# Adding tokens and residual through PSUM: ScalarE begins the banks of the second layer and of the attention

### Which function is being tuned?

```python
xn = layernorm(x)
# attention without softmax, so it folds into one 256x256 matrix and one row per batch element
a   = einsum('bthd,bshd->bhts', q, k);  ctx = einsum('bhts,bshd->bthd', a, v)
att = groupnorm_over_tokens(ctx) @ out_w.T + out_b
# ffn: nine paths, each token takes the one with the highest score
x_mixed   = three_tap_mix(xn)
h         = einsum('bsd,pdm->bspm', x_mixed, W1) + b1
stacked   = einsum('bspm,pmd->bspd', h, W2) + b2
scores    = tanh(x_mixed @ Wo1 + bo1) @ Wo2 + bo2
collapsed = stacked at argmax(scores)
out = x + att + layernorm(xn + collapsed) * gamma + beta
```

### What does the change do?

Before, VectorE added xn to the second layer's result, and x and the attention's result to the sum; the attention's row came in by a seventh matmul per half, split into a high and a low part on 65 partitions. After, ScalarE copies xn into the second layer's bank for pairs 1 to 3 ahead of the matmuls (`begin_ffn`), and x into the attention's bank for all pairs (`begin_attention`); the matmuls accumulate onto that. VectorE adds the row to x beforehand (`add_row`), takes moments straight from the bank, and makes one `combine` per half. Banks and all four lists are changed with it. Parts of the diff:

```diff
-        ps_attn = [bank[2 + p % 2] for p in range(PAIRS)]
-        ps_attn_end = bank[5]
+        ps_attn = [bank[6 - p % 2] for p in range(PAIRS)]
+        ps_attn_end = bank[0]
...
+            def begin_ffn(p):
+                if p < 2:
+                    act.wait_ge(xn_even_ready, PAIRS - 1)
+                    act.wait_ge(xn_odd_ready, PAIRS + 1)
+                    act.wait_ge(masked, max(n for n, h in enumerate(ps_h) if h is ps_ffn[p]) + 1)
+                else:
+                    act.wait_ge(z_ready, p - 1)
+                nc.scalar.activation(halves(ps_ffn[p]), xn[:, pair(p), 0:D], ACT.Copy).then_inc(ffn_begun, 1)
+
+            def begin_attention(p):
+                if p < 2:
+                    act.wait_ge(masked, max(n for n, h in enumerate(ps_h) if h is ps_attn[p]) + 1)
+                elif p == 2:
+                    act.wait_ge(out_ready, 1)
+                act.wait_ge(x_row_ready, p + 1)
+                if p < PAIRS - 1:
+                    nc.scalar.activation(halves(ps_attn[p]), x_sb[:, pair(p), :], ACT.Copy).then_inc(attn_begun, 1)
+                else:
+                    act.wait_ge(z_ready, PAIRS - 1)
+                    nc.scalar.activation(attn_half(p, 0), x_sb[:, 2 * p, :], ACT.Copy).then_inc(attn_begun, 1)
+                    act.wait_ge(out_ready, 2)
+                    nc.scalar.activation(attn_half(p, 1), x_sb[:, 2 * p + 1, :], ACT.Copy).then_inc(attn_begun, 1)
...  ScalarE's list, end
             choices(1)
             hidden_high(3)
             hidden_high(4)
-            bias(7)
             bias(8)
             bias(9)
+            turned_map()
             hidden_high(5)
             hidden_high(6)
             hidden_high(7)
             hidden_high(8)
-            turned_map()
+            begin_ffn(1)
+            output_matrix()
+            begin_ffn(2)
+            begin_attention(0)
             hidden_high(9)
-            output_matrix()
+            begin_ffn(3)
+            begin_attention(1)
+            begin_attention(2)
+            begin_attention(3)
...  VectorE
-                link(nc.vector.tensor_tensor(attn_row[:, :], ps_row[0:ROW_PARTS, 0:D], row_bias[:, :], ALU.add))
-                link(nc.vector.tensor_copy(row_parts[:, :], attn_row[:, :]))
-                nc.vector.tensor_tensor(row_parts[32:33, :], attn_row[32:33, :], row_parts[32:33, :].bitcast(F32),
-                                        ALU.subtract).then_inc(attn_row_ready, 1)
+                nc.vector.tensor_tensor(attn_row[:, :], ps_row[:, 0:D], row_bias[:, :],
+                                        ALU.add).then_inc(attn_row_ready, 1)
+
+            def add_row(p):
...
+                nc.vector.tensor_tensor(x_sb[:, pair(p), :], x_sb[:, pair(p), :],
+                                        attn_row[:, :].rearrange("p (o d) -> p o d", o=1).to_broadcast([P, 2, D]),
+                                        ALU.add).then_inc(x_row_ready, 1)
...  z_rows
-                nc.vector.tensor_tensor(z[:, p % 2, :, :], halves(ps_ffn[p]), xn[:, pair(p), 0:D],
-                                        ALU.add).then_inc(z_ready, 1)
-                dve.wait_ge(z_ready, p + 1)
+                if p == 0:
+                    link(nc.vector.tensor_tensor(z[:, 0, :, :], halves(ps_ffn[0]), xn[:, pair(0), 0:D], ALU.add))
                 for t in range(2):
-                    last = nc.vector.bn_stats(z_stats[:, 2 * p + t, :], z[:, p % 2, t, :])
+                    last = nc.vector.bn_stats(z_stats[:, 2 * p + t, :], z_half(p, t))
...  z_moments
+                if p >= 2:
+                    dve.wait_ge(out_ready, p - 1)
                 for t in range(2):
-                    last = nc.vector.scalar_tensor_tensor(z[:, p % 2, t, :], z[:, p % 2, t, :],
+                    last = nc.vector.scalar_tensor_tensor(z[:, p % 2, t, :], z_half(p, t),
                                                           z_mv[:, 2 * p + t, 0:1], gamma, ALU.subtract, ALU.mult)
-                after["u", p] = done(last)
+                last.then_inc(z_ready, 1)
+
+            def combine_half(p, t):
+                dve.wait_ge(z_ready, p + 1)
+                dve.wait_ge(z_rstd_ready, p + 1)
+                dve.wait_ge(attn_ready, 2 * p + t + 1 if p == PAIRS - 1 else 2 * (p + 1))
+                dve.nop(nofuse=True)
+                return nc.vector.scalar_tensor_tensor(out_sb[:, 2 * p + t, :], z[:, p % 2, t, :],
+                                                      z_rstd[:, 2 * p + t:2 * p + t + 1], attn_half(p, t),
+                                                      ALU.mult, ALU.add)
...  VectorE's list, end
             mask(6)
             mask(7)
             head_variance()
+            mask(8)
+            w2_last_low()
+            group_norm()
             path_rows(1)
-            group_norm()
-            mask(8)
-            mask(9)
             z_rows(0)
             attention_row()
+            add_row(0)
+            matrix_low()
             z_moments(0)
-            matrix_low()
+            mask(9)
             z_rows(1)
+            combine(0)
             z_moments(1)
-            combine(0)
-            combine(1)
-            add_attention(0)
+            add_row(1)
+            add_row(2)
+            add_row(3)
             z_rows(2)
             z_moments(2)
+            z_rows(3)
+            combine(1)
+            z_moments(3)
             combine(2)
-            z_rows(3)
-            add_attention(1)
-            z_moments(3)
-            add_attention(2)
-            combine(3)
-            add_attention_half(3, 0)
-            add_attention_half(3, 1)
+            combine_end(0)
+            combine_end(1)
...  TensorE: attention
-                          for c in range(DC)], ended=False)
-                mm(ps, row_ones[:, :], row_parts[:, :], start=False, stop=True)\
+                          for c in range(DC)], started=True)\
                     .then_inc(attn_ready, 1)
...  TensorE's list, middle and end
             hidden_split(5)
+            quadratic_form()
             means()
+            scores(1)
             hidden_split(6)
-            quadratic_form()
-            scores(1)
+            hidden_split(7)
+            maps()
+            route(1)
             head_average()
-            hidden_split(7)
-            route(1)
             hidden_split(8)
-            maps()
             head_spread()
             hidden_split(9)
             ffn(0, 0)
             ffn(0, 1)
             output_row()
+            output_map()
             ffn(1, 0)
-            output_map()
             ffn(1, 1)
             attention(0, 0)
             attention(0, 1)
```

More of the change, by code:

```diff
@@ L23 @@
 SPLIT_ROWS = 65
-ROW_PARTS = 65
 WARM = 19
@@ L38, in columns @@
     late = places([("feature_rank", NJ), ("rank", E), ("bo2", E), ("wo2", E),
-                   ("part_rows", 1), ("rows", 2 * D), ("b2", D), ("head_mask", P), ("head_mean", P), ("beta", D), ("out_b", D),
+                   ("rows", 2 * D), ("b2", D), ("head_mask", P), ("head_mean", P), ("beta", D), ("out_b", D),
                    ("gamma", D)])
@@ L90, in block_kernel @@
         ident_bf = sb("ident_bf", [P, P], BF16)
-        row_bias = sb("row_bias", [ROW_PARTS, D])
+        row_bias = sb("row_bias", [P, D])
         minus_half = sb("minus_half", [P, 1])
@@ L101, in block_kernel @@
             part(early_sb, early_at, n) for n in ("ident", "bq", "gnw", "gnb", "tap", "b1", "bo1")]
-        feature_rank, rank, bo2, wo2, part_rows, rows, b2, head_mask, head_mean, beta, out_b, gamma = [
+        feature_rank, rank, bo2, wo2, rows, b2, head_mask, head_mean, beta, out_b, gamma = [
             part(late_sb, late_at, n) for n in (
-                "feature_rank", "rank", "bo2", "wo2", "part_rows", "rows", "b2", "head_mask",
+                "feature_rank", "rank", "bo2", "wo2", "rows", "b2", "head_mask",
                 "head_mean", "beta", "out_b", "gamma")]
@@ L171, in block_kernel @@
         attn_lo = sb("attn_lo", [P, DC, D], F32R)
-        attn_row = sb("attn_row", [ROW_PARTS, D])
-        row_parts = sb("row_parts", [ROW_PARTS, D], F32R)
-        row_ones = sb("row_ones", [ROW_PARTS, P], F32R)
+        attn_row = sb("attn_row", [P, D])
         bank = [ctx.enter_context(nc.psum_tensor(f"ps_bank{i}", [P, 512], F32)) for i in range(8)]
@@ L210, in block_kernel @@
              "center_ready", "xm_ready", "prep_ready")]
+        ffn_begun, attn_begun, x_row_ready = [sem(n) for n in ("ffn_begun", "attn_begun", "x_row_ready")]
         (xm_hi_ready, xm_lo_ready, w1_hi_ready, w1_lo_ready, w2_hi_ready, w2_lo_ready, w2_last_ready, path_bias_ready,
@@ L251, in attn_half @@
         def attn_half(p, t):
-            ps = ps_attn_end if (p, t) == (PAIRS - 1, 1) else ps_attn[p]
+            ps = ps_attn_end if (p, t) == (PAIRS - 1, 0) else ps_attn[p]
             return ps[:, D * t:D * (t + 1)]
@@ L487, in _ @@
             attention_high(0)
+            token_rows()
             router(0)
             mixed_high(0)
```

(102 more changed lines are left out.)

### Where does the old version spend its time?

One profiled execution on the slowest core, in us unless ns is written; L12 is line 12 of the kernel. 1 busy time (PEld: TensorE's weight loads), 2 busy tenths in 40 slices (PEclk: granted clock), 3 DMA queues, 4 the chain that ended last, 5 costly groups with the idle time before them and its releaser, 6 DMA issues.

```text
span 68.3 us, 1175 instructions; the slowest of 8 cores (67.5 to 68.3 us)
## 1 busy us (share of the span) xinstructions
PE 63.4 (93%) x388; PEld 52.7 (77%) x388; DVE 54.1 (79%) x162; ACT 32.9 (48%) x58; POOL 27.2 (40%) x33
## 2 busy tenths in 40 slices
PE   3999998999999999999999999999999999999900
PEld 1333686898889874599889787999999999999900
DVE  4437886998999939966777998689967999899960
ACT  0430399769769599696991493995030000000000
POOL 3104779900000039216392079299399400500400
PEclk9999999999999999999999999999999999999999
DMA  0495599999920000000000000000000002200444
GB/s 0 133 317 202 70 365 410 270 293 297 279 107 3 0 0 10 0 0 0 0 5 0 0 0 10 0 0 0 0 0 0 0 10 73 81 5 0 154 163 145
DMA packets 3014, 5.80 MB, mean 85 GB/s; under 512 B 432, under 2 KB 2480, under 8 KB 2880
## 3 DMA queue, kind: packets, MB, share of 16 engines
q1 hardware_dynamic: 2400, 5.13, 24.0%
q10 hardware_dynamic: 576, 0.52, 2.2%
q0 software_dynamic: 32, 0.07, 0.3%
HBM read 4.68 MB, written 1.05 MB: 84 GB/s over the span
## 4 chain that ended last, share of the span: by engine, by line
PE 76%; DVE 6%; DMA 6%; POOL 4%; issue 3%; DVEq 1%; POOLq 0%
PE ps_bank L921 24%; PE ps_bank L997 13%; DMA x_sb<-x 6%; PE ps_bank L1093 5%; PE ps_bank L978 4%; PE ps_bank L958 4%; PE ps_bank L981 3%; PE ps_bank L984 3%; PE ps_bank L928 3%; PE ps_bank L1011 2%; DVE x_stats L538 2%; POOL x_rstd L284 2%; POOL xn L292 2%; PE ps_bank L946 2%; PE ps_bank L1041 1%
## 5 line engine op out<-in xcount | busy, mean ns | idle before, releaser
L306 POOL TENSOR_TENSOR hm_lo<-hm,hm_hi 128x512 fp32r<-128x512 f32 (+1 forms) x10 | 12.7, 1284 | 9.5 <-ACT hm_hi L419 9.4
L997 PE MATMUL ps_bank<-xm,w_sb 128*128 128x256 f32 x40 | 9.6, 381 | 0.0
L921 PE MATMUL ps_bank<-w_hi,hm_hi 128*128 128x256 f32 x32 | 9.4, 295 | 0.0
L921 PE MATMUL ps_bank<-w_hi,hm_lo 128*128 128x256 f32 x32 | 9.0, 280 | 0.0
L921 PE MATMUL ps_bank<-w_lo,hm_hi 128*128 128x256 f32 x32 | 9.0, 280 | 0.0
L1162 PE MATMUL ps_bank<-warm 128*128 128x512 bf16 x19 | 6.9, 548 | 1.2 <-DVE warm L809 1.2
L631 DVE SCALAR_TENSOR_TENSOR hm<-chosen,late_sb,ps_bank 128x512 f32<-128x512 bf16 (+1 forms) x10 | 7.0, 741 | 1.3 <-ACT chosen L387 1.1
L997 PEld LDWEIGHTS ps_bank<-xm,w_sb 128*128 128x128 f32 x40 | 7.2, 190 | 0.8
L321 POOL TENSOR_TENSOR z_rstd<-z_var,minus_half 128x2 f32<-128x2 f32 x4 | 3.4, 856 | 9.8 <-DVE z_var L777 9.8
L311 POOL TENSOR_TENSOR w_lo<-w_sb,w_hi 128x256 fp32r<-128x256 f32 x4 | 2.8, 726 | 11.3 <-ACT w_last L407 11.3
L394 ACT ACTIVATE ps_bank<-ps_bank,early_sb 128x512 f32<-128x512 f32 (+1 forms) x10 | 6.2, 654 | 1.2 <-PE ps_bank L984 1.2
(11 more groups left out here) (141 smaller groups left out, 148.5 us busy)
## 6 DMA issues: line engine op xcount, KB each, us to landing
w_sb<-w SPq DMA_DIRECT2D x2, 640.0 KB, 8.4
attn_w_sb<-attn_w SPq DMA_DIRECT2D x1, 1280.0 KB, 7.7
late_sb<-late SPq DMA_DIRECT2D x1, 896.0 KB, 10.4
out<-x_sb SPq DMA_DIRECT2D x3, 256.0 KB, 2.2
x_sb<-x ACTq DMA_DIRECT2D x4, 128.0 KB, 4.7
x_sb<-x SPq DMA_DIRECT2D x4, 128.0 KB, 4.5
out<-x_sb SPq DMA_DIRECT2D x2, 128.0 KB, 1.8
early_sb<-early POOLq DMA_DIRECT2D x1, 73.0 KB, 4.5
```

What stands on the lines that cost most here:

```text
L306: nc.gpsimd.tensor_tensor(hm_lo[g][0:r, j, :], hm[0:r, j, :], hm_hi[g][0:r, j, :].bitcast(F32), ALU.subtract).then_inc(hm_lo_ready, 1)
L921: last = mm(ps, a, r, start=(i == 0 and not started), stop=(i == len(todo) - 1 and ended))
L997: last = mm(ps_h[n][:, toks], w1_sb[:, c, chunk(j)], xm[:, c, GT * g + PT * first:GT * g + PT * (first + pairs)], start=(c == 0), stop=(c ...
```

### What were the times without the change?

| | |
|---|---|
| median of 3 runs | 70.26 us (70.15 to 77.74) |
| profiled execution: time, span of the slowest core | 70.09 us, 68.3 us |
| granted TensorE clock | 0.99 to 1.0 of full speed on every core |
| PE busy | 63.4 us (93%), 388 matmuls |
| DVE (VectorE) busy | 54.1 us (79%) |
| ACT (ScalarE) busy | 32.9 us (48%) |
| POOL (GpSimd) busy | 27.2 us (40%) |
| chain that ended last | PE 76%, DVE 6%, DMA 6%, POOL 4%, issue 3% |

### What happened to the run time?

The kernel now needs 5.0% more time.

The changed kernel takes 74.34 us (median) against 70.28 us beside it; the ratio is 1.050 (95% interval 1.044 to 1.056). Medians here are over all executions, while ratios leave out the slow ones, in which the cores of one die were granted less clock or the time was over 1.5% above the fastest (79.11 us is the longest). It is slower, as forecast, but by about two and a half times what was forecast (5.0% against 2.0%), and outside the range.

A forecast was written before the change was run, and what follows sets the result against it. TensorE bounds the kernel from 12 to about 65 us, then VectorE's additions and the last store; waits of 2.4 us less 0.24 end ffn(3) about 1.9 us later, the tail saves 0.5: 71.7 us, range 70.1 to 72.8.

The forecast's parts named there:

- three waits of TensorE: Ahead of ffn(0,0), attention(0,0) and ffn(2): waits the prediction thought would not stay covered, together 2.4 us.
- the second and third wait: TensorE ahead of attention(0,0), 0.85 us idle, and ahead of ffn(2), about 0.45 us.
- The wait ahead of attention(0, 0): Second wait: ScalarE's copy comes 4.2 us after output_map, the 28 matmuls of ffn(1) cover 3.3; 0.85 us idle.
- The wait ahead of ffn(0, 0): First wait: later chosen paths delay hidden_high(3), (4) and GpSimd's subtractions, w2_last_low stands behind four masks; about 1.1 us late.
- The wait ahead of ffn(2): Third wait: mask(9) and hidden_high(9) come later, so hidden_low(9) ends about 0.45 us after attention(0).
- The end: Behind ffn(3): combine(1) awaits attention(1), then moments(3), combine(2) and two last combines; 5.5 us instead of about 6.
- the 2 us that the prediction allowed: Row matmuls leave TensorE, VectorE loses additions and row splitting, its last step shrinks: some 2 us off if waits stayed covered.

### Why the prediction had the sign right and the size wrong

**The main cause.** The change is slower because its order lists were changed with it, not because ScalarE begins the banks. With the new arithmetic and the old lists the kernel took 69.52 us against 70.12 us (ratio 0.991); with the old arithmetic and the new lists it took 73.68 us (ratio 1.047, as the change itself with 1.050). The largest single piece is one VectorE instruction, `path_rows(1)`, which compares the second group's chosen paths with the path numbers: moved behind the group norm and `w2_last_low` (the subtraction that gives the low part of the second layer's last weights), it began together with three subtractions of GpSimd and took 4.05 us, where it had taken 0.88 us before. With its operand read from PSUM, and all else as in the change, it took 0.76 us and the kernel 72.04 us instead of about 74.2.

**The step that failed: `path_rows(1)` was put at nothing.** The prediction reckoned with three waits of TensorE, 1.1, 0.85 and 0.45 us, and costed every VectorE instruction at the duration it had before. It names neither `path_rows(1)` nor what GpSimd does at the moment to which it moves, and so took VectorE to be free when the attention's matrix needed it. VectorE was 2 us late, TensorE's wait ahead of attention(0, 0) was 1.8 us instead of 0.85, and the granted clock fell behind it. The trace of before held the hint: there the same instruction ran 0.88 us beside a GpSimd subtraction, and 0.49 us for the first group. The Trainium skill, in "SBUF — State Buffer", section "Who interferes with whom", says that VectorE in a 2-port mode and GpSimd block each other on a shared pair of ports, whoever issues first holding it for its whole instruction. The trace agrees that one side stops altogether, but the wait outlasted three GpSimd instructions, until 0.3 us behind the last, not one; that `path_rows(1)` runs in such a mode, and which of the two began first (they are listed within 0.02 us of each other), no run here shows.

**What was left of the sum without that step.** From the first matmul of ffn(0, 0) to the last of ffn(3) a core took 17.8 us before. The prediction made this 0.8 us longer (ffn(3) ends 1.9 us later, of which 1.1 lie ahead of ffn(0, 0)). In the changed kernel it was 2.2 us longer (20.0 us) on the cores at full clock and 3.2 us (21.0) on the two at the low one; with `path_rows(1)` reading PSUM it was 0.9 us longer (18.6 to 18.7), and the kernel's 72.04 us are near the 71.7 of the forecast. That this comes so close is partly luck: the second and third wait then came to 0.7 us instead of the forecast 1.3.

**The wait ahead of attention(0, 0): the chain began elsewhere.** The prediction put it at 0.85 us, from the end of `output_map` (TensorE's matmuls for the attention's matrix) through that matrix's subtraction, pair 0's moments and two copies by ScalarE. It measured 1.8 us. The subtraction was itself 1.35 us late, because VectorE came out of `path_rows(1)` 2 us too late for pair 0's first addition. With that instruction reading PSUM the wait was 0.4 to 0.5 us, under the forecast.

**The wait ahead of ffn(0, 0): right, but hidden by the other.** The prediction said 1.1 us, from the chosen paths coming 0.7 us later (39.27 us instead of 38.51: 0.76) and from `w2_last_low` behind four masks. TensorE did wait 1.1 us for just that. But in the changed kernel the chain that ended last did not pass through it: it ran through VectorE, held up in `path_rows(1)`, so that a shorter wait here would, by that chain, only have made the next one longer (no run took this wait away alone). With `path_rows(1)` held up no longer, it counts: with `w2_last_low` moved back to the first group's masks, `path_rows(1)` began 0.2 us ahead of GpSimd and took 0.49 us, and the kernel took 71.45 us. That is 0.6 us less than the 72.04 us of the kernel that reads PSUM, and this wait was 0.6 us shorter in it (0.5 us instead of 1.1).

**The wait ahead of ffn(2): overrated.** Predicted at 0.45 us; in the changed kernel it was hidden or 0.2 us.

**The clock: not in the sum.** Behind the 1.8 us wait, in most executions, one to four of the eight cores ran at the 1.2 GHz level for a few microseconds (granted clock 0.50 from 56 to 58 us), and the slowest core sets the time. With the wait filled by matmuls of zeros the kernel took 73.41 us, beside 74.22 us without; the one execution of the unfilled kernel in which no core fell took 73.24 us.

**The end: right.** The prediction gave VectorE 5.5 us from the end of ffn(3) to its last instruction instead of 6. In the traces it was 5.1 us (64.62 to 69.76) against 6.0 us (60.06 to 66.02). Part of that is lost again behind it: from VectorE's last instruction to the end of the span the cores took 2.3 to 2.4 us before and 2.5 to 2.8 after. VectorE now has pair 2's result done, and its store can leave, 0.9 us ahead of the last instruction instead of 1.6 us; that this is the reason was not tested. The saving of arithmetic was real, but small: 0.6 us in all with the old lists, of the 2 us that the prediction allowed if every wait stayed covered.

**The sum.** Of the 4.1 us that the changed kernel lost on the chip of the experiments (74.22 to 70.10), the instruction beside GpSimd makes some 2.2 us (74.22 to 72.04), 0.8 of it by the clock. The remaining 1.9 us are the other list changes, about 2.5 us (72.04 to 69.52), less the 0.6 us that the arithmetic saves with the old lists. The traces of these two kernels divide the 2.5 us: ffn(0, 0) starts 1.5 us later (mean of the cores, 43.43 instead of 41.95 us), and from there to the end of ffn(3) it takes 18.6 to 18.7 us instead of 17.4. Of the later start 0.6 us are `w2_last_low`; what each other list change costs, the later route(1) (the matmuls that bring the chosen paths) among them, was not run alone and stays open.

### What carries over to other kernels?

When an instruction of VectorE moves, look up what GpSimd runs at its new place, not only which inputs it awaits: here a start 0.2 us earlier or later decided 3.6 us, and reading the operand from PSUM removed the question. When a change brings new arithmetic and a new order, run each with the other's old half before judging either. Before adding a wait to a sum, see whether the chain to the end passes through it: here 1.1 us of TensorE's waiting did not, until another wait was gone. And look at the clock behind a wait: the 1.8 us here cost 0.8 us more than their length.

### What did the runs show of the hardware?

- `path_rows(1)` (64x512 to fp32r) took 0.49 us from SBUF (bf16) undisturbed, 0.76 us from PSUM (f32) beside GpSimd's three subtractions, and 4.05 us from SBUF when it began with them, on all eight cores; GpSimd did not let it in between its three instructions. Before, begun 0.6 us ahead of the end of a GpSimd subtraction, it was done 0.28 us behind that end, although GpSimd went straight on to its next instruction, head_rstd. What sets the two cases apart is open.
- The hindrance goes both ways: GpSimd's head_rstd took 0.87 us while VectorE's two-input subtraction from SBUF ran beside it, and 0.69 us without; the three subtractions took 3.90 us instead of 3.76 when `path_rows(1)` had begun 0.2 us ahead of them.
- After a wait of TensorE of 1.8 us the granted clock fell to 0.50, the 1.2 GHz level, on some cores and not on others that had waited as long (core 2 and core 3 of one execution); with the new lists alone it fell on one core behind a wait of 1.6 us; with `path_rows(1)` reading PSUM it did not fall behind waits of 1.1 to 1.3 and 0.4 to 0.5 us.
